# Late loads and z stores moved to SyncE's queue, and the expert matrices cast to bf16 in DRAM

### What does this kernel compute?

```python
x = x + attn(layernorm(x), W_Q, W_K, W_V, W_O)     # 16 heads of 128, causal
x = x + experts(layernorm(x), A, B, Wr, br)

# attn, per head
scores = where(causal, -1e9, (x Wq)(x Wk)^T / sqrt(128))
z = softmax(scores) @ (x Wv);   out = sum over heads of z Wo
# experts
probs = softmax(x @ Wr.T + br); e = argmax(probs)
out = (B[e] @ (A[e] @ x)) / 64 * max(probs)
```

### What was edited?

SyncE issues what GpSimd did before in the heads besides weights: the z stores of all heads up to 14 (one step after their `pv`), and in heads 14 and 15, between the transposes, the loads of `faT`, of the first three tiles of x and of the first two pairs of `zin`. In heads 0 to 13 GpSimd, which now issues up to two pieces of `wo` in a step, goes on after the 64 pieces of `wo` with 32 casts of [128, 512] pieces from DRAM to DRAM, from `fa` and `fb` (float32) to `fab` and `fbb` (bf16). `faT` and `fbB` are then loaded as bf16 in 8 pieces each; `fbB` comes in two halves behind the first two transposes to `gT`. After the heads GpSimd first does the small operations of the second norm (`g_scale`), waits for the first `gT`, and only then loads the further tiles of x and `zin`; rows of x are loaded four tiles ahead instead of five. The waits of the other engines follow the new semaphores.

```diff
+    fab_d = nc.dram_tensor("fab", [128, DC * ER], BF16).ap()
+    fbb_d = nc.dram_tensor("fbb", [128, 4 * D], BF16).ap()
...
+        def z_loaded(j):
+            return (zi_first[j], 64) if j < 2 else (zi_ld[j % 2], 64 * (j // 2))
+        def xt_loaded(i):
+            return (xt_first[i], 64) if i < 3 else (xt_ld[i % NXT], 64 * len(range(i % NXT, i + 1, NXT))
+                                                    - (64 if i % NXT < 3 else 0))
...
-                    pe.wait_ge(fa_ld, 256)
+                    pe.wait_ge(fa_ld, 128)
...
             def load_wo(i):
+                if i >= 64:
+                    c = (i - 64) // 2 * 512
+                    dst, src = (fbb_d, fb_d) if i % 2 else (fab_d, fa_d)
+                    pool.dma_start(out=dst[:, c:c+512], in_=src[:, c:c+512]).then_inc(f_cast, 16)
+                    return
                 h, c = i // 4, i % 4
                 pool.dma_start(out=woT[:, c, h, :], in_=wo_d[h*128:(h+1)*128, c*512:c*512+512]).then_inc(wo_ld, 16)
-
-            def store_z(m):
-                g, h, p = PVS[m]
-                pool.wait_ge(z_ev, m + 1)
-                pool.dma_start(out=zd_d[p, :, h, :], in_=zs[:, m % 4, :]).then_inc(zs_st[m % 4], 16)
-
-            def stored_z(p):
-                last = PV_RANK[(14, p)]
-                for r in range(4):
-                    pool.wait_ge(zs_st[r], 16 * len(range(r, last + 1, 4)))
 
             def load_z(j, q):
                 p = P3[2 * j] // 2
                 if q == 0:
-                    stored_z(p)
-                    if j >= 2:
-                        pool.wait_ge(o_mm, 8 * (j - 1))
+                    for r in range(4):
+                        pool.wait_ge(zs_st[r], 16 * (Z_OUT // 4))
+                    pool.wait_ge(o_mm, 8 * (j - 1))
                 h0, h1 = 4 * q, min(15, 4 * q + 4)
                 pool.dma_start(out=zin[:, j % 2, h0:h1, :], in_=zd_d[p, :, h0:h1, :]).then_inc(zi_ld[j % 2], 16)
 
-            def load_fa(q):
-                pool.dma_start(out=faT[:, q, :], in_=fa_d[:, 512*q:512*q+512]).then_inc(fa_ld, 16)
-
-            def load_fb(q):
-                pool.dma_start(out=fbB[:, q // 4, (q % 4)*512:(q % 4)*512+512],
-                               in_=fb_d[:, 512*q:512*q+512]).then_inc(fb_ld, 16)
-
             def xt_load(i, q):
-                if i >= NXT and q == 0:
+                if i == 4 and q == 0:
+                    pool.wait_ge(v_mm, 128)
+                elif i == 5 and q == 0:
+                    for r in range(3):
+                        pool.wait_ge(pT_big[r], 16 * len(range(r, 128, 3)))
+                elif i >= NXT and q == 0:
                     pool.wait_ge(out_st[i % NXT], 64 * (i // NXT))
...
-                    if 16 * h + k - 1 in PV_AT:
-                        store_z(PV_AT[16 * h + k - 1])
...
-                        elif pieces < 64:
+                        elif pieces < 96:
                             load_wo(pieces)
                             pieces += 1
+                            if k % 2 and pieces < 96:
+                                load_wo(pieces)
...
-            for k in range(16):
-                at_step(14, k)
-                if 16 * 14 + k - 1 in PV_AT:
-                    store_z(PV_AT[16 * 14 + k - 1])
-                if k == 0 and pieces < 64:
-                    load_wo(pieces)
-                    pieces += 1
-                elif k == 4:
-                    pool.wait_ge(pv_mm, 8 * 14)
-                    pool.wait_ge(qk_mm, qk_count(15, 3))
-                elif 6 <= k < 10:
-                    xt_load(0, k - 6)
-                    load_z(0, k - 6)
-                elif 10 <= k < 14:
-                    load_fa(2 * (k - 10))
-                    load_fa(2 * (k - 10) + 1)
-            pool.wait_ge(s_mm, 15 * CHUNKS)
-            for k in range(16):
-                at_step(15, k)
-                if 240 + k - 1 in PV_AT and PV_AT[240 + k - 1] < Z_OUT:
-                    store_z(PV_AT[240 + k - 1])
-                if k < 8:
-                    load_fa(8 + k)
-                elif k < 12:
-                    xt_load(1, k - 8)
-                    load_z(1, k - 8)
-            pool.wait_ge(qk_mm, qk_count(15, 7))
-            pool.wait_ge(v_mm, 128)
-            for q in range(4):
-                xt_load(2, q)
-            for q in range(16):
-                load_fb(q)
+                            if k % 2 and pieces < 96:
+                                load_wo(pieces)
+                                pieces += 1
+            g_scale(0)
+            g_scale(1)
+            pool.wait_ge(g_T[0], 16)
             for q in range(4):
                 xt_load(3, q)
             for q in range(4):
+                load_z(2, q)
+            for q in range(4):
                 xt_load(4, q)
-            for seq in range(240, 256):
-                pool.wait_ge(p_sem(seq), 16 * (p_uses(seq) + 1))
-            for q in range(4):
-                xt_load(5, q)
-            g_scale(0)
-            g_scale(1)
-            for q in range(4):
-                load_z(2, q)
             for i in range(NT):
                 if i + 2 < NT:
                     g_scale(i + 2)
@@ -951,9 +925,9 @@
                 if i:
                     for q in range(4):
                         store(i - 1, q)
-                    if i + 5 < NT:
+                    if i + 4 < NT:
                         for q in range(4):
-                            xt_load(i + 5, q)
+                            xt_load(i + 4, q)
...
+            def store_z(m):
+                g, h, p = PVS[m]
+                sp.wait_ge(z_ev, m + 1)
+                sp.dma_start(out=zd_d[p, :, h, :], in_=zs[:, m % 4, :]).then_inc(zs_st[m % 4], 16)
+            def stored_z(p):
+                last = PV_RANK[(14, p)]
+                for r in range(4):
+                    sp.wait_ge(zs_st[r], 16 * len(range(r, last + 1, 4)))
+            def load_z(j, q):
+                p = P3[2 * j] // 2
+                if q == 0:
+                    stored_z(p)
+                h0, h1 = 4 * q, min(15, 4 * q + 4)
+                sp.dma_start(out=zin[:, j, h0:h1, :], in_=zd_d[p, :, h0:h1, :]).then_inc(zi_first[j], 16)
+            def load_fa(q):
+                if q == 0:
+                    sp.wait_ge(f_cast, 16 * 32)
+                    sp.wait_ge(qk_mm, qk_count(15, 3))
+                sp.dma_start(out=faT[:, 2*q:2*q+2, :].rearrange("p c e -> p (c e)"),
+                             in_=fab_d[:, 1024*q:1024*q+1024]).then_inc(fa_ld, 16)
+            def load_fb(q):
+                if q == 0:
+                    sp.wait_ge(qk_mm, qk_count(15, 5))
+                    sp.wait_ge(v_mm, 124)
+                sp.dma_start(out=fbB[:, q // 2, (q % 2)*1024:(q % 2)*1024+1024],
+                             in_=fbb_d[:, 1024*q:1024*q+1024]).then_inc(fb_ld, 16)
+            def xt_load(i, q):
+                if q == 0:
+                    if i == 0:
+                        sp.wait_ge(pv_mm, 8 * 14)
+                    elif i == 1:
+                        sp.wait_ge(s_mm, 15 * CHUNKS)
+                    else:
+                        sp.wait_ge(qk_mm, qk_count(15, 7))
+                        sp.wait_ge(v_mm, 128)
+                t = P3[i]
+                sp.dma_start(out=xt[i][:, 512*q:512*q+512],
+                             in_=x_d[t*128:(t+1)*128, 512*q:512*q+512]).then_inc(xt_first[i], 16)
+            def late_loads(h, k):
+                n = 16 * (h - 14) + k
+                if 6 <= n < 14:
+                    load_fa(n - 6)
+                if 9 <= n < 13:
+                    xt_load(0, n - 9)
+                if 13 <= n < 17:
+                    load_z(0, n - 13)
+                elif 18 <= n < 22:
+                    load_z(1, n - 18)
+                elif 22 <= n < 26:
+                    xt_load(1, n - 22)
+                elif 26 <= n < 30:
+                    xt_load(2, n - 26)
...
             for seq in range(256):
                 p_turn(seq)
+                if seq - 1 in PV_AT and PV_AT[seq - 1] < Z_OUT:
+                    store_z(PV_AT[seq - 1])
+                if seq >= 224:
+                    late_loads(seq // 16, seq % 16)
             for t in range(NT):
                 g_turn(t)
+                if t < 2:
+                    for q in range(4):
+                        load_fb(4 * t + q)
```

More of the change, by code:

```diff
@@ L188, in build_program @@
         zs_st = [sem(f"zs_st{i}") for i in range(4)]
+        zi_first = [sem(f"zi_first{i}") for i in range(2)]
         zi_ld = [sem(f"zi_ld{i}") for i in range(2)]
+        f_cast = sem("f_cast")
         fa_ld = sem("fa_ld")
@@ L204, in build_program @@
         dve_own = sem("dve_own")
+        xt_first = [sem(f"xt_first{i}") for i in range(3)]
         xt_ld = [sem(f"xt_ld{i}") for i in range(NXT)]
@@ L417, in out_proj @@
                 if dmc == 0:
-                    pe.wait_ge(zi_ld[i // 2 % 2], 64 * (i // 4 + 1))
+                    pe.wait_ge(*z_loaded(i // 2))
```

(4 more changed lines are left out.)

### What does the profiler show before the change?

One profiled execution on the slowest core, in us unless ns is written; L12 is line 12 of the kernel. 1 busy time (PEld: TensorE's weight loads), 2 busy tenths in 40 slices (PEclk: granted clock), 3 DMA queues, 4 the chain that ended last, 5 costly groups with the idle time before them and its releaser, 6 DMA issues.

```text
span 1438.0 us, 26145 instructions; the slowest of 8 cores (1423.0 to 1438.0 us)
## 1 busy us (share of the span) xinstructions
PE 1305.9 (91%) x8256; PEld 762.5 (53%) x8256; DVE 760.5 (53%) x1600; ACT 572.4 (40%) x1217; POOL 338.5 (24%) x667
## 2 busy tenths in 40 slices
PE   2799999999999999999999989983876799999997
PEld 2664664665666566566566546652433344444443
DVE  4755546546545654654655566553462345444444
ACT  2444555545555554554554555552331011011010
POOL 2113212212222222221221222121115032223212
PEclk9999999999999999999999999996898899999999
DMA  8909768978878977987987899659769365574633
GB/s 202 310 31 131 120 104 138 130 110 125 130 106 111 143 124 105 143 120 104 138 121 114 128 136 130 111 91 115 113 107 210 61 167 132 125 160 136 152 88 132
DMA packets 378405, 185.28 MB, mean 129 GB/s; under 512 B 329376, under 2 KB 363680, under 8 KB 376096
## 3 DMA queue, kind: packets, MB, share of 16 engines
q1 hardware_dynamic: 322448, 96.51, 40.5%
q0 software_dynamic: 55824, 87.10, 33.9%
HBM read 116.99 MB, written 24.64 MB: 98 GB/s over the span
## 4 chain that ended last, share of the span: by engine, by line
PE 76%; DMA 10%; DVE 5%; issue 4%; ACT 3%; SPq 1%; POOL 1%; DVEq 0%; ACTq 0%; POOLq 0%
PE acc L361 26%; PE acc L350 13%; PE sc L423 13%; PE sc L381 7%; PE acc L398 7%; DMA pT<-pbig 5%; PE sc L440 4%; DVE negm L551 2%; DMA wvp<-wv 2%; ACT pbig L710 2%; PE acc L460 2%; PE sc L460 2%; DMA xst<-x 2%; DMA gT<-gb 1%; DVE bst L527 1%
## 5 line engine op out<-in xcount | busy, mean ns | idle before, releaser
L361 PE MATMUL acc<-xnT,wqk 128*128 128x512 bf16 x2048 | 464.1, 380 | 2.8 <-ACT zs L698 2.4
L551 DVE TENSOR_REDUCE negm<-sc 128x1 f32<-128x1024 f32 (+7 forms) x256 | 241.7, 985 | 230.8 <-PE sc L381 212.7
L361 PEld LDWEIGHTS acc<-xnT,wqk 128*128 128x128 bf16 x2048 | 196.4, 98 | 222.7 <-issue 6.8
L710 ACT ACTIVATE pbig<-sc,nmx 128x1024 bf16<-128x1024 f32 (+7 forms) x256 | 234.9, 924 | 100.2 <-DVE nmx L554 99.6
L350 PE MATMUL acc<-wvp,xnT 128*128 128x256 bf16 x2048 | 247.7, 275 | 1.7 <-DMA wvp<-wv 1.6
L350 PEld LDWEIGHTS acc<-wvp,xnT 128*128 128x128 bf16 x2048 | 196.0, 99 | 32.4 <-issue 6.2
L423 PE MATMUL sc<-woT,zin 128*128 128x512 bf16 x900 | 204.0, 379 | 0.0
L398 PE MATMUL acc<-pT,vs 128*128 128x256 bf16 x1024 | 139.3, 282 | 57.3 <-DMA pT<-pbig 49.4
L381 PE MATMUL sc<-kT,qT 128*128 128x512 bf16 (+3 forms) x640 | 162.0, 351 | 14.2 <-ACT pbig L710 10.4
L807 POOL DMA_DIRECT2D zd<-zs x120 | 66.0, 550 | 435.0 <-ACT pbig L710 309.2
L398 PEld LDWEIGHTS acc<-pT,vs 128*128 128x128 bf16 x1024 | 101.3, 101 | 88.3 <-issue 64.2
(11 more groups left out here) (81 smaller groups left out, 1189.3 us busy)
## 6 DMA issues: line engine op xcount, KB each, us to landing
xst<-x SPq DMA_DIRECT2D x16, 1024.0 KB, 15.6
xt<-x POOLq DMA_DIRECT2D x64, 256.0 KB, 4.6
out<-xt POOLq DMA_DIRECT2D x64, 256.0 KB, 3.2
woT<-wo POOLq DMA_DIRECT2D x64, 128.0 KB, 4.3
wqk<-wq POOLq DMA_DIRECT2D x60, 128.0 KB, 4.2
zd<-zs POOLq DMA_DIRECT2D x120, 64.0 KB, 2.7
wvp<-wv POOLq DMA_DIRECT2D x56, 128.0 KB, 4.6
wqk<-wk POOLq DMA_DIRECT2D x56, 128.0 KB, 4.0
```

Of the source, the lines that this page charges most:

```text
L361: mm = pe.matmul(acc[b][:, 0:512], wqk[:, n % 3, dc, :], xnT[:, j, dc, :], start=(dc == 0), stop=(dc == DC-1))
L551: then_own(dve.tensor_reduce(negm[:, r, c:c+1], sc[n % 3][:, 0:min(1024, keys - 1024 * c)], axis=AX.X, op=ALU.max, negate=True))
L710: act.activation(p_rows(seq)[:, 1024*c:1024*c+w], sc[n % 3][:, 0:w], AF.Exp, bias=nmx[:, seq % 4:seq % 4 + 1], accum_out=sums[:, seq % 4, ...
```

### How fast was the old version?

| | before |
|---|---|
| median of 3 runs | 1437.97 us (1432.07 to 1438.81) |
| profiled execution, its own time | 1439.56 us |
| its span on the slowest core | 1438.0 us (cores 1423.0 to 1438.0 us) |
| TensorE matmuls busy | 1305.9 us (91%) |
| VectorE, ScalarE, GpSimd busy | 760.5, 572.4, 338.5 us |
| SyncE's DMA queue (q1): share of 16 DMA engines over the span | 40.5% |
| GpSimd's DMA queue (q0): the same | 33.9% |
| TensorE idle ahead of the `pv` matmuls, whole span | 57.3 us, 49.4 of it ended by transposes of `pbig` |
| moved by DMA | 185.28 MB |

### Did it help?

The edit saved 2.8% of the run time.

The changed kernel takes 1395.75 us, the kernel before 1438.58 us in the same session (medians of 5 runs each). The ratio is 0.972, 95% interval 0.9688 to 0.9751: 2.8% faster. Some executions, of the changed kernel and of most others, had one die (four of the eight cores) at a lower clock; they are left out of the ratios and of what is said of single cores.

What follows compares the result with a forecast made beforehand. TensorE was taken as busy nearly all the time except for transpose waits in heads 14, 15 and the passage to the third stage. From 1438 us, 40 and 6 off and 7 added gave 1399 us, range 1380 to 1425.

Steps and rivals of the forecast that it cites:

- The 40 us of waits: Heads 14, 15 and passage to the third stage: of 53.5 us waiting for transposes, a quarter stays, 40 us gained.
- The reason given for it: Heads 14, 15 and passage: GpSimd's loads stretch transposes; half the expert-matrix bytes leave, others go singly between transposes or behind gT.
- That the transposes are stretched by a second queue beside them: Heads 14, 15 and passage: loads GpSimd issues stretch the transposes on the path; 44.5 us and 9.0 us of waits.
- The clock, 6 us: Stretches with clock at 0.79 and 0.74: with less idling the clock should not fall, some 6 us more gained.
- The price in the heads, 7 us: Heads before 14: casts in heads 8 to 13 and z stores in SyncE's queue cost 7 us more.
- The way to a slower kernel: In 16 heads, copies between transposes hold up SyncE's queue: 3.5 us each, 56 us, about 1448 us; chance of slower 0.07.

### Why was the prediction right?

The prediction gave 1399 us; measured were 1395.75 us, against 1438.58 us before.

**The main cause.** In the last two heads and at the passage to the third stage, TensorE waited for DMA transposes of P, because GpSimd's queue was loading x, z and the expert matrices at the same time. The wait for transposes of P, median of the cores in 940 to 1135 us, fell from 39.0 to 8.7 us, and that for the first transpose to gT, 9.0 us on the slowest core, to 1.9 us. The largest part comes from the new order and spacing of the loads: with these alone, everything still issued by GpSimd and loaded as float32, the kernel took 1410.4 us, ratio 0.9795. Within this, fbB and x tiles 3 to 5 have to go behind the first gT together: 1434.03 us with fbB moved alone, 1434.44 us with the x tiles moved alone, 1420.61 us with both. The remaining 0.75 points of ratio came only with SyncE's issue and the casts together: added to order and spacing, the casts gave 0.9813 and SyncE's issue 0.9807, both within the interval of order and spacing alone (0.9767 to 0.9823), while all three gave 0.972 (0.9688 to 0.9751). On the median core SyncE's issue does gain some 5 us by itself (1396.5 against 1401.2 us), and the casts do not (1403.3 us).

A transpose that lands late costs little by itself: in 660 to 900 us of the kernel before, where TensorE still has Q, K and V to compute, the transposes of the long rows of P landed in a median of 6.1 us, no sooner than the 5.9 us of 940 to 1100 us, and TensorE waited for them for 4.0 us in all. What cost time were above all single ones of 17 to 21 us in the heads that have little else to compute.

**The 40 us of waits: right.** The prediction took the 44.5 us for transposes of P and the 9.0 us for gT as the ceiling and let a quarter remain. On the slowest cores 10.7 + 1.9 = 12.6 us of 53.5 remained, 24%. The quarter was an allowance and not worked out from rows; that it was met to a point is luck.

**The reason given for it: right in part.** The prediction named three reasons in one breath: fewer bytes of the expert matrices, pieces set singly between the transposes, and loads moved behind the first gT. For the waits for P the first is none by itself. With the casts alone the wait for P stayed at 39.8 us; the kernel took 1430.84 us, ratio 0.9929, because the wait for the first gT went. And the changed kernel moves more in 940 to 1100 us than the kernel before (22.5 against 18.9 MB in the two queues) while a transpose of the long rows lands in 3.8 instead of 5.9 us. What the casts do beyond that is let SyncE load faT: SyncE's copies here are all between equal types, and with the casts undone GpSimd's loads of faT ran against the transposes of head 14 again, which took 8.90 and 10.59 us on the chain of waits. The Trainium skill, "DMA: Bandwidth & Descriptors", section "SWDGE vs HWDGE vs iDMA", states that a cast during a DMA is open to GpSimd's transfers only; no run here tries it otherwise.

**That the transposes are stretched by a second queue beside them: borne out, how it comes about not shown.** GpSimd's share of the DMA engines in 940 to 1100 us fell from 36.8% to 8.4%, SyncE's rose from 41.8% to 65.7%, and the wait fell by three quarters. In 940 to 1100 us, on the slowest cores, the transposes of the long rows landed in a median of 5.5 to 6.1 us in all seven kernels whose loads GpSimd issued, whatever their order, in 4.3 us where SyncE issued all of them but faT and fbB, and in 3.8 us in the changed kernel; with nothing but the issuer moved back to GpSimd it was 5.5 us. So the order took away the longest landings, and the queue shortened the ordinary ones. The Trainium skill, "DMA: Bandwidth & Descriptors", section "Queues, rings and completion order", has each DMA engine take turns packet by packet between the queues that have work. The trace agrees in so far as transposes of the long rows, one of which took 17.39 us under the last burst of GpSimd's loads, landed in a median of 3.8 us with the copies in their own queue; the turns themselves are not in the trace.

**The clock, 6 us: nearly right.** The prediction let the clock stay up where it had been 0.79 and 0.74. It was 0.87 and 1.00 in the same stretches, which hold other work now. All matmuls together, the same work in both kernels, were busy 4.4 us less on the slowest cores, and 6.2 us less in the mean of the six cores whose matmuls are all in the trace.

**The price in the heads, 7 us: too high.** By 940 us VectorE had executed a mean of 1107.5 instructions per core instead of 1109.9, some 2 us behind at 540 in 440 us. Three kernels with the heads of the kernel before had 1106.6 to 1109.0, though, and in 500 to 940 us, where the casts lie, the changed kernel was not behind (540.5 against 540.0). So a price of the casts and z stores is not shown; one of 7 us, some 8 or 9 instructions, would have stood out. The waits for P outside 900 to 1140 us do not show one either: per core they were 7.3 us before and 6.4 us after in the mean (for the long rows 3.9 and 6.4 us, for the short rows 3.4 and 0.0 us). The 5 us or so too much here are the term behind the 3.8 us by which the gain (42.8 us) exceeded the forecast (39 us); the clock, up to 1.6 us less than forecast, goes the other way.

**The way to a slower kernel: did not come.** That plain copies between the transposes hold up SyncE's queue in each head would have shown as 3.5 us more per head. Outside 900 to 1140 us the waits for transposes of long rows rose by 5.3 us in all on the slowest cores (20.9 - 10.7 = 10.2 us instead of 4.9), 0.4 us for each of 14 heads, and by 2.6 us in the mean of the cores.

### What carries over to other kernels?

Where an engine waits for a short transfer, look at what other queues move in that very stretch, and first move out whatever isn't needed yet; and move all of it, since a second group of loads takes the place of the first (0.5% and 0.5% alone, 1.7% together, and the wait for P untouched by either alone). What has to stay can go into the queue of the short transfers, one piece between two of them. A cast that binds a load to GpSimd's queue can be made earlier, into DRAM, while the DMA engines have room; alone it gained 0.7% here, and behind the new order of the loads it gained only together with the change of queue.

### What did the runs show of the hardware that was not expected?

- Copies of 256 KB standing between transposes in SyncE's queue cost TensorE little in heads 14 and 15: its longest wait for a transpose in 900 to 1140 us was 4.1 us on the slowest core, with this one queue at 65.7% of the DMA engines in 940 to 1100 us. SyncE's own issuing came onto the chain of waits instead, with single steps of 0.4 to 1.7 us. The chain of waits of the changed kernel in head 14, and its last line at the passage (start us, us, what; L952 issues a transpose, L958 a z store, L976 and L996 loads of faT and x):

```profile
972.32 1.65 SPq L952
974.07 0.50 SPq L958
974.61 0.43 SPq L976
975.19 1.16 SPq L952
...
978.09 1.72 SPq L952
979.86 1.55 SPq L976
981.44 0.43 SPq L996
...
985.34 8.61 DMA pT<-pbig
...
1076.13 24.12 DMA gT<-gb
```

- The passage still has a long transpose. The last line is the second transpose to gT, which stands behind four pieces of fbB in SyncE's queue, with GpSimd's loads of x and zin running beside it: it took 24.12 us, 10.91 us of them to be issued by SyncE, longer than the first in the kernel before (19.18 us). TensorE had the output projection of further tiles to do meanwhile and waited only 1.9 us for gT in 900 to 1140 us; on this core, the slowest, the stretch from the first matmul on gT to the end took 317.9 us, on the other seven 313.0 to 314.4 us. Whether the fbB pieces or GpSimd's loads stretched it was not tried.
- The 32 casts from DRAM to DRAM, 256 KB of float32 read and 128 KB of bf16 written each, landed in a median of 4.7 us (from `fa`) and 5.2 us (from `fb`), where the weight loads into SBUF beside them, of the same size, took 4.0 to 4.2 us. What they cost the heads is within the scatter of single executions.
- Kernels whose waits differ by 6 to 10 us (24.0, 18.1 and 14.5 us for P) took the same time within the intervals. The time is that of the slowest of 8 cores; in the timed runs of the kernel without casts that core was 6 to 16 us above the median of the cores, in those of the changed kernel 7 to 10 us. On the median core SyncE's issue does show in the time (1396.5 against 1401.2 us). The casts shorten the waits for P by 6 us and not the time, on the slowest core or the median one (1403.3 us); why was not found.
